# Masks taken by VectorE's adding maximum instead of mask matmuls, and one copy moved from VectorE to ScalarE, in a four-layer gated attention kernel

## What was changed

1. **Wide self attention.** The mask matmuls of line 1069 go. VectorE's `tensor_reduce` becomes, for each head, two `tensor_tensor_reduce` of 128x256: each reads the scores from the bank and the mask from SBUF, writes minus their sum into the SBUF place of the probabilities and takes its minimum, which is the negative maximum. ScalarE's exponential reads that SBUF place with scale -1, in place, and not the bank. VectorE now waits before it writes until that place has been turned two groups earlier (ScalarE's wait of before). TensorE's scores wait for the maxima of the round before (`maxed`) instead of the exponentials.
2. **The copies of the turned heads** in the wide self attention: ScalarE takes heads 2 and 3, VectorE 0 and 1. The waits of `turn` and `mix` count accordingly.
3. **Narrow attention with a row mask.** The four mask matmuls of line 886 go; eight `tensor_tensor_reduce` of 128x256 write the masked scores into `c.roped`, which only this takes, and give the positive maximum; the first two steps of the split change sign. The turned mask (line 917) stays.
4. **The last transfer** is laid out with eight rows of the output to a partition instead of one (`max_dma_last_dim=4096`).

```diff
@@ stage_narrow_heads
+    masked = c.roped[:, :, :].rearrange("p j (t k) -> p (j t) k", k=S)
...
-                    else:
-                        pe.matmul(scores[u][:, :], c.ident_bf[:, :],
-                                  row_mask[:, b * QT:(b + 1) * QT, :].rearrange("p t k -> p (t k)"), start=True, stop=False)
...
-                                       c.kparts[rows(u), g, b * S:(b + 1) * S], start=False, stop=(t == QT - 1 or row_mask is None),
-                                       skip_group_check=row_mask is None)
+                                       c.kparts[rows(u), g, b * S:(b + 1) * S],
+                                       start=(t == 0 and row_mask is not None), stop=True, skip_group_check=True)
...
+                    else:
+                        for t in range(QT):
+                            best = dve.tensor_tensor_reduce(masked[:, u * QT + t, :], scores[u][:, t * S:(t + 1) * S],
+                                                            row_mask[:, i // GN * QT + t, :], 1.0, LOWEST, ALU.add, ALU.max,
+                                                            c.nm[:, i % 2, u, t:t + 1])
+                        best.then_inc(maxed, 1)
...
+                    v.link(dve.tensor_scalar(high, nm, -1.0, None, ALU.mult))
+                    v.link(dve.scalar_tensor_tensor(out=c.nm_rest[:, :, :], in0=nm, scalar=-1.0, in1=high, op0=ALU.mult,
+                                                    op1=ALU.subtract))
@@ stage_wide_attention
+    on_act = (2, 3) if masked else (3,)
+    n_act, n_dve = len(on_act), 4 - len(on_act)
...
-                    pe.wait_ge(exped, 4 * (k - 1) + 2 * p + 2)
+                    pe.wait_ge(maxed if masked else exped, 4 * (k - 1) + 2 * p + 2)
...
-                if masked:
-                    for u in range(2):
-                        r = slice(u * DH, (u + 1) * DH)
-                        pe.matmul(scores[2 * p + u][:, :].rearrange("p (t k) -> p t k", t=QT), c.lead[r, :], c.m_key[r, b:b + 1, :].to_broadcast([DH, QT, S]),
-                                  start=True, stop=False)
...
+            def mask_and_max(k, s):
+                b, _, _ = place(k, s)
+                if k >= 2:
+                    dve.wait_ge(turned, 4 * (k - 2) + s + 1)
+                for t in range(QT):
+                    least = dve.tensor_tensor_reduce(probs(k, s)[:, t, :], scores[s][:, t * S:(t + 1) * S], c.m_key[:, b, :],
+                                                     -1.0, -LOWEST, ALU.add, ALU.min, c.pair_nmx[:, k % 2, s, t:t + 1])
+                least.then_inc(maxed, 1)
...
-                if i:
+                if i and 2 not in on_act:
                     copy(i - 1, 2)
...
-                            ex = act.activation(probs(i, s)[:, t, :], scores[s][:, t * S:(t + 1) * S], ACT.Exp,
-                                                bias=c.pair_nmx[:, i % 2, s, t:t + 1],
+                            p = probs(i, s)[:, t, :]
+                            ex = act.activation(p, p if masked else scores[s][:, t * S:(t + 1) * S], ACT.Exp,
+                                                bias=c.pair_nmx[:, i % 2, s, t:t + 1], scale=-1.0 if masked else 1.0,
...
-                    act.wait_ge(turned, 4 * (i - 1) + 4)
                     if i >= 2:
                         act.wait_ge(mixed, i - 1)
-                    act.copy(c.probsT[:, 3, :], turn_bank(4 * (i - 1) + 3)[:, :]).then_inc(copied_last, 1)
+                    for s in on_act:
+                        act.wait_ge(turned, 4 * (i - 1) + s + 1)
+                        act.copy(c.probsT[:, s, :], turn_bank(4 * (i - 1) + s)[:, :]).then_inc(copied_last, 1)
@@ stage_experts3
-            pool.dma_start(tokens_out.rearrange("(n p) d -> p n d", p=P), odd.rearrange("(n p) d -> p n d", p=P),
+            pool.dma_start(tokens_out.rearrange("(p n) d -> p (n d)", p=P), odd.rearrange("(p n) d -> p (n d)", p=P), max_dma_last_dim=4096,
                            accum_op=ALU.add).then_inc(joined, 16)
```

More of the change, by code:

```diff
@@ L965, in _ @@
                     dve.wait_ge(scored, per * i + u + 1)
[L966 to L967 removed]
+                    if row_mask is None:
+                        dve.tensor_reduce(c.nm[:, i % 2, u, :], scores[u][:, :].rearrange("p (t k) -> p t k", t=QT),
+                                          AX.X, ALU.max, negate=True).then_inc(maxed, 1)
+                    else:
[4 more added lines that the diff above has]
+                        best.then_inc(maxed, 1)
                 dve.wait_ge(maxed, per * (i + 1))
@@ L1075, in score @@
                                        c.qT[r, g, (b * QT + t) * P:(b * QT + t + 1) * P], c.kT[r, g, b * S:(b + 1) * S],
-                                       start=not masked, stop=(t == QT - 1 or not masked))
+                                       start=True, stop=True)
                         if t == QT - 1:
@@ L1087, in turn @@
                         last = h - 3
-                        if last % 4 == 3:
-                            pe.wait_ge(copied_last, last // 4 + 1)
+                        if last % 4 in on_act:
+                            pe.wait_ge(copied_last, n_act * (last // 4) + on_act.index(last % 4) + 1)
                         else:
-                            pe.wait_ge(copied, 3 * (last // 4) + last % 4 + 1)
+                            pe.wait_ge(copied, n_dve * (last // 4) + last % 4 + 1)
                     for kt in range(QT):
@@ L1232, in _ @@
                         dve.wait_ge(scored, 4 * i + s + 1)
-                        dve.tensor_reduce(c.pair_nmx[:, i % 2, s, :], scores[s][:, :].rearrange("p (t k) -> p t k", t=QT),
-                                          AX.X, ALU.max, negate=True).then_inc(maxed, 1)
+                        if masked:
+                            mask_and_max(i, s)
+                        else:
+                            dve.tensor_reduce(c.pair_nmx[:, i % 2, s, :], scores[s][:, :].rearrange("p (t k) -> p t k", t=QT),
+                                              AX.X, ALU.max, negate=True).then_inc(maxed, 1)
                         if i == 1 and s % 2:
@@ L1304, in _ @@
                         act.wait_ge(maxed, 4 * i + s + 1)
-                        if i >= 2:
+                        if i >= 2 and not masked:
                             act.wait_ge(turned, 4 * (i - 2) + s + 1)
                         for t in range(QT):
-                            ex = act.activation(probs(i, s)[:, t, :], scores[s][:, t * S:(t + 1) * S], ACT.Exp,
-                                                bias=c.pair_nmx[:, i % 2, s, t:t + 1],
+                            p = probs(i, s)[:, t, :]
+                            ex = act.activation(p, p if masked else scores[s][:, t * S:(t + 1) * S], ACT.Exp,
+                                                bias=c.pair_nmx[:, i % 2, s, t:t + 1], scale=-1.0 if masked else 1.0,
                                                 accum_out=c.pair_sum[:, i % 2, s, t:t + 1])
```

10 lines of the change are left out of this document (6 added, 4 removed).

## What the kernel has to compute

```python
# layer 0 (narrow: 16 heads of 8), mask by length of the keys
score = where(key_valid, q @ k.T / sqrt(128), -1e9);  softmax;  @ v
# layer 2 (wide: 16 heads of 64, two inner layers, each self then cross)
sim = where(mask[:, None, None, :], q @ k.T, -max)    # self attention only
attn = softmax(sim);  out = attn @ v;  out @ Wo + bo + x
# layer 3 (narrow: 16 heads of 8), mask over query and key
scores = where(attn_mask == 0, -60000.0, q @ k.T / sqrt(8));  softmax;  @ v
```

## The kernel as it stood

| | us |
|---|---|
| median of three runs | 1339.86 (1337.04 to 1342.0) |
| the profiled execution | 1338.0 |
| its span on the core | 1335.9 |
| mean granted TensorE clock | 0.959 of full |
| VectorE busy | 885.3 |
| ScalarE busy | 696.7 |
| GpSimd busy | 299.5 |

### Its profile

One profiled execution on the slowest core, in us unless ns is written; L12 is line 12 of the kernel. 1 busy time (PEld: TensorE's weight loads), 2 busy tenths in 40 slices (PEclk: granted clock), 3 DMA queues, 4 the chain that ended last, 5 costly groups with the idle time before them and its releaser, 6 DMA issues. The chain is left out here.

```text
span 1335.9 us, 24150 instructions
## 1 busy us (share of the span) xinstructions
PE 1212.9 (91%) x8332; PEld 792.9 (59%) x8332; DVE 885.3 (66%) x2767; ACT 696.7 (52%) x1937; POOL 299.5 (22%) x600
## 2 busy tenths in 40 slices
PE   6888779989999989999989999999999879897995
PEld 2445556746756756757746757657657634444584
DVE  4767466697687587688487688487677566567531
ACT  2566223337657448568358478277377245652232
POOL 5000000004406205316105216016135000001335
PEclk8899788999999999999999999999999988999997
DMA  6100000020020010010200100200000130001043
GB/s 177 66 2 2 1 1 1 1 81 1 1 65 1 31 52 1 1 64 1 64 19 0 41 25 2 73 9 2 1 1 1 48 118 1 1 2 36 19 112 30
DMA packets 41555, 38.66 MB, mean 29 GB/s; under 512 B 3561, under 2 KB 34847, under 8 KB 41436
## 3 DMA queue, kind: packets, MB, share of 16 engines
q1 hardware_dynamic: 37792, 34.66, 8.4%
q0 software_dynamic: 3280, 2.44, 1.3%
q10 hardware_dynamic: 364, 0.02, 0.0%
HBM read 34.15 MB, written 3.96 MB: 29 GB/s over the span
## 5 line engine op out<-in xcount | busy, mean ns | idle before, releaser
L1264 POOL TENSOR_SCALAR probsT<-probsT,pair_inv 128x256 f32<-128x256 f32 x256 | 117.1, 478 | 688.1 <-DVE pair_inv L1185 688.1
L1233 DVE TENSOR_REDUCE pair_neg_max<-bank 128x2 f32<-128x512 f32 x256 | 160.2, 683 | 44.0 <-PE bank L1074 44.0
L1191 DVE COPY probsT<-bank 128x512 f32<-128x512 f32 x192 | 127.5, 677 | 58.1 <-PE bank L1094 58.1
L1308 ACT ACTIVATE roped<-bank,pair_neg_max 128x256 f32<-128x256 f32 x256 | 117.6, 485 | 36.6 <-DVE pair_neg_max L1233 36.6
L1308 ACT ACTIVATE probsT<-bank,pair_neg_max 128x256 f32<-128x256 f32 x256 | 117.4, 482 | 35.9 <-DVE pair_neg_max L1233 35.8
L1264 POOL TENSOR_SCALAR roped<-roped,pair_inv 128x256 f32<-128x256 f32 x256 | 116.8, 478 | 80.1 <-DVE pair_inv L1185 80.1
L1074 PE MATMUL bank<-kT,qT 64*128 64x256 f32 x1024 | 130.8, 383 | 0.0
L1109 PE MATMUL bank<-probsT,v_tok 128*64 128x256 f32 x1024 | 124.7, 386 | 0.0
L1074 PEld LDWEIGHTS bank<-kT,qT 64*128 64x128 f32 x1024 | 95.6, 187 | 23.2 <-issue 7.1
L1141 PE MATMUL bank<-w_attn,xT 128*128 128x512 f32 x192 | 96.7, 633 | 13.1 <-PEq L1492 6.1
L966 DVE TENSOR_REDUCE neg_max_heads<-bank 128x2 f32<-128x512 f32 x128 | 79.5, 683 | 33.5 <-PE bank L890 32.9
(11 more groups left out here) (353 smaller groups left out, 2269.0 us busy)
## 6 DMA issues: line engine op xcount, KB each, us to landing
w_attn<-in_L_xattn_Wq SPq DMA_DIRECT2D x4, 512.0 KB, 3.9
w_attn<-in_L_xattn_Wk SPq DMA_DIRECT2D x4, 512.0 KB, 5.0
w_attn<-in_L_xattn_Wv SPq DMA_DIRECT2D x4, 512.0 KB, 6.2
w_attn<-in_L_xattn_Wo SPq DMA_DIRECT2D x4, 512.0 KB, 7.3
ew<-in_L_xattn_ff_w SPq DMA_DIRECT2D x8, 256.0 KB, 2.9
w_attn<-in_L_xattn_cWq SPq DMA_DIRECT2D x4, 512.0 KB, 4.2
w_attn<-in_L_xattn_cWk SPq DMA_DIRECT2D x4, 512.0 KB, 5.4
w_attn<-in_L_xattn_cWv SPq DMA_DIRECT2D x4, 512.0 KB, 6.6
```

Of the source, the lines that this page charges most:

```text
L1191: dve.tensor_copy(c.probsT[:, s, :], turn_bank(4 * k + s)[:, :]).then_inc(copied, 1)
L1233: dve.tensor_reduce(c.pair_nmx[:, i % 2, s, :], scores[s][:, :].rearrange("p (t k) -> p t k", t=QT), AX.X, ALU.max, negate=True).then_inc( ...
L1264: done = pool.tensor_scalar(p, p, c.pair_inv[:, k % 2, s, t:t + 1], 1.0, ALU.mult, ALU.mult)
L1308: ex = act.activation(probs(i, s)[:, t, :], scores[s][:, t * S:(t + 1) * S], ACT.Exp, bias=c.pair_nmx[:, i % 2, s, t:t + 1], accum_out=c.p ...
```

## Timing with the edit

Change in run time: -1.6%.

The changed kernel takes 1319.03 us (median; 1317.42 to 1321.48), the kernel before beside it 1340.77: a ratio of 0.9844, 95% interval 0.9818 to 0.9871. The profiled execution took 1321.48 against 1338.0, with a span of 1319.4 us. The forecast was 1319.

The account below looks back on a forecast made before the run. TensorE was taken to bound the kernel, with narrow rounds passing to VectorE. Wide 6.4, narrow 12.8 and transfer 1.6 sum to 20.8 us off 1338.0, giving 1317.2; that execution lay 1.9 below the median, so 1319, range 1312 to 1332.

Parts of the forecast that it names:

- Adding maximum 0.38 apart: VectorE's adding maxima: 0.38 us each one behind another, eight taking 3.00 us a group; bounds 0.34 and 0.47.
- Wide loop of VectorE 5.65, under TensorE's 5.89: Wide steady group: the loop tying VectorE to TensorE sums to 5.65 us, 0.24 below TensorE's 5.89.
- The copy on VectorE isn't in that loop: Wide self attention: the copy taken from VectorE comes last in its round; its 0.6 us pays for dearer maxima.
- ScalarE's exponentials cost nothing more: Wide self attention: reading SBUF instead of PSUM taken as 0 extra per exponential, bounded by 0 and 0.09 us.
- Wide start: group 2's scores 0.45 later, 1.6 us a stage won: Wide start: VectorE is late, so only five groups win 0.34 us each, less 0.11; four stages give 6.4 us.
- Narrow round bound by VectorE at 4.11: Narrow steady round: falls from 4.90 to 4.11 us with VectorE the limit, winning 0.79 of 0.97; five rounds 4.0.
- Narrow start 3.0, last round -0.6: Each narrow half: removed masks win 3.0 us at the start; the last round, without scores, gives back 0.6.
- Last transfer 1.6: Final output transfer: longer rows save 1.6 us, the middle of 0 and 3.1, all on the path.
- Dearer maxima: Rival 1: adding maxima 0.44 us each beside busy engines, wide loop 6.13, narrow round 4.59, total 1334; 13%.
- ScalarE as the bound: Rival 2: SBUF-source exponentials, 0.09 us or more each, and ScalarE's second copy remove the wide gain, total 1325; 9%.
- GpSimd and VectorE blocking each other: Rival 3: in wide self attention maxima and GpSimd's multiplies block each other over SBUF, +25 us, total 1365; 6%.
- Matmuls that go without freeing their time: Rival 4: in both stages mask matmuls go but the clock or another wait takes their time, total 1337; 4%.

Follow-up runs that it names:

- the two doses: Changed kernel plus unread VectorE reductions in each wide self attention group: one of half a bank, ratio 0.9835 to the kernel before; two of a whole bank, 1.0053.
- the mean over the kernels: From first narrow scores to the experts: seven kernels with the narrow edit mean 105.05 us, three without it 117.93.
- the second dose: Changed kernel with two unread whole-bank VectorE reductions (1.2 us) in each wide self attention group: 1345.62 us, ratio 1.0053 to the kernel before.

## Review

### Why the prediction came out, step by step

- **Mask matmuls cost 0.34 us a wide group and 0.97 a narrow one.** Held: 6.23 to 5.89 or 5.90, and 4.90 to 3.93.
- **Adding maximum 0.38 apart.** Missed, 0.345. The forecast took the spacing from line 780's rows, with a PSUM destination and a float mask; here the destination is SBUF and the mask bf16, and the accumulator's read takes 0.08 where it took 0.14. No run tells which of the two does it. The forecast's own low bound was 0.34.
- **Wide loop of VectorE 5.65, under TensorE's 5.89.** The bound was right; the two doses put its slack at 0.46, against 0.24.
- **The copy on VectorE isn't in that loop.** Shown by putting it back: no change. The forecast said that it pays for the dearer maxima; that payment wasn't needed.
- **ScalarE's exponentials cost nothing more.** As a term missed, 0.04 us each; as a cost, 0.4 us in all. Here the Trainium skill (VectorE: DVE Perf Modes, section on the TRN2 errata) gives 224 cycles from SBUF and 172 from PSUM as fixed costs, at its 1.2 GHz an estimated 0.04 us of difference, and the trace agrees: 0.49 against 0.45. The 1.5 us that the forecast derived by it were too much: with the dearer exponentials 0.37 us were still in hand, as the three copies behind them took 1.53 us together where it had up to 1.8.
- **Wide start: group 2's scores 0.45 later, 1.6 us a stage won.** Held: 0.36 later, and 1.41, 1.63, 1.60, 1.62 won; in sum 6.26 against 6.4.
- **Narrow round bound by VectorE at 4.11.** This step failed. With 0.345 its own sum gives 0.53 + 3.72 + 0.06 - 0.44 = 3.87, and TensorE's 3.93 stays the bound, by the 0.11 us in hand that the rows show. That is 5 x 0.18 = 0.9 us a half more than forecast.
- **Narrow start 3.0, last round -0.6.** Missed the other way. From a half's first instruction to the start of its last mix it is 37.95 and 37.14 us instead of 44.12 and 43.57: 6.2 and 6.4 won. Of these 4.85 are the five steady rounds and -0.27 the last round, which leaves 1.6 and 1.9 for the start. Two terms were too large. Group 0's masks (1.79 and 1.01 us ahead of its scores) gave only 0.37 and 0.11, and 0.5 and 0.6 on the mean over the kernels, because the fill behind them took longer instead; the forecast had set aside 0.6 for the clock, which was too little. And in the first half group 2's masks gave 0.26 of the 0.97, with TensorE waiting 0.55 for ScalarE behind its table load, a wait that the forecast didn't have. In sum the misses cancel: 12.9 measured over the kernels (12.6 within the two halves of the one pair of traces), 12.8 forecast.
- **Last transfer 1.6.** Held: 1.9 from the issue to the end of the span, 1.3 to 1.6 in the stretch behind the experts' start.
- **Rivals.** Dearer maxima: no. ScalarE as the bound: no, 0.37 us in hand. GpSimd and VectorE blocking each other: no. The adding maxima take 0.42 us beside a busy GpSimd in the wide stage and 0.42 beside an idle one in the narrow, and GpSimd's multiplies 0.478 to 0.479, as before. The Trainium skill (SBUF — State Buffer, "SBUF: two separate sides") has a VectorE instruction with two SBUF inputs lock GpSimd out; the maxima have one, and the trace agrees. What a block of that size would have cost, the second dose shows: 1.2 us of more VectorE work a group made the kernel slower than before. Matmuls that go without freeing their time: no in the steady rounds, but in good part yes for group 0 of the narrow attention.
- **The total.** 1319.03 against 1319 is luck in its last digits. The forecast took 20.8 us off 1339.86. The kernel before, timed again, has a median of 1340.77, 21.7 above the changed kernel; the stages that the change touches show 19.5 in the pair of traces, and the narrow attention's misses went both ways.

### What to carry to other kernels

Price work moved onto another engine by the loop that ties that engine to the bound, not by busy shares: in the wide attention VectorE had 0.46 us of room in that loop and over 1 us of idle time a group, and in the narrow one 0.11 of room. Then show the loop with two doses, one inside the room and one beyond. And read a small edit by the length of its own stage, which repeated within 0.04 us, where the whole kernel moved by 3 us through clocks elsewhere.

### What the runs showed that I had not expected

Work taken from TensorE while its clock is low can be largely lost if a fixed fill stands behind it: four matmuls of 1.7 us put back cost 0.1 us in one half, up to 0.9 in the other. And a stall can cost more than its length: after a stretch with TensorE busy 1.94 of 4.00 us, the next ran at a granted clock of 0.67, and 2.00 us of scores took 3.04; in one of the four stages the same stall left the clock at 1.00.
